# Scores of two heads in the halves of the array, more of the bias on TensorE, values three chunks behind, and an opening in pieces

## What was changed

Queries and keys are stored as two parts of four bytes each (fp32r: a rounded part and a rest) in place of three bf16 parts, and a score is 49 rows: three products of 16 rows and one row of the shift. The even head of a pair lies in rows 0 to 48, the odd one in rows 64 to 112, and their two matmuls follow each other. Six pairs a tile get their bias on TensorE in place of four. The values run three chunks behind the scores, and `prob` has four buffers. TensorE's loop goes over two batches a lap with all seven tiles written out in its body, in place of a loop over tiles, and the last three chunks of a lap are finished before the next lap begins. In the opening TensorE waits for three loads; the other weights count for the keys' loop. The table of positions goes to DRAM in rows of 476 numbers by GpSimd's queue, comes back whole as `strip`, and GpSimd copies it into `bias` in six pieces between its products. ScalarE's copy of a second part and VectorE's step for a third fall away, with the waits on them. The branch for shifted scores, which these inputs do not take, is fitted to the new layout (not shown).

```diff
 NC = NK // KC
 KT = NK // 2
 CONV = QT // 4
-PARTS = 6
-QPART = (0, 0, 1, 1, 0, 2)
-KPART = (0, 1, 0, 1, 2, 0)
-KROWS = PARTS * HD
-SHIFT = 3
+PARTS = 3
+QPART = (0, 0, 1)
+KPART = (0, 1, 0)
+PROW = (0, HD, 2 * HD + 1)
+SROW = 2 * HD
+KROWS = PARTS * HD + 1
+HALF = 64
+HPT = H // 2
...
+PIECES, PIECE = 16, 476
+STRIP = PIECES * PIECE
+STRIP_AT = POSN * POSN - FEAT + 1 - STRIP
...
-        qp = sb(early, "qp", [C, 3, U, QT], BF16)
-        r1 = sb(early, "r1", [C, U, QT], F32)
+        qp = sb(early, "qp", [C, 2, U, QT], F32R)
         xkv = sb(early, "xkv", [C, B * NK], F32)
-        zero_bf = sb(early, "zero_bf", [SHIFT * H * TOK // N, N], BF16)
+        zeros = sb(early, "zeros", [H * TOK // N, N], F32)
+        strip = sb(early, "strip", [KC, BROWS, POSN], F32)
         early.close()
-        SLOTS, PSLOTS = 3, 3
-        PE_PAIRS = (5, 11, 17, 23)
-        LAG = 2
+        SLOTS, PSLOTS = 3, 4
+        PE_PAIRS = (3, 8, 12, 17, 22, 26)
+        LAG = 3
-        kst = [sb(mid, f"kst{s}", [128, H, NK], BF16) for s in range(2)]
+        kst = [sb(mid, f"kst{s}", [128, HPT, NK], F32R) for s in range(2)]
-        qst = sb(mid, "qst", [128, NQ, H, QT], BF16)
+        qst = sb(mid, "qst", [128, NQ, HPT, QT], F32R)
...
             sp.dma_start(wq_sb[:], wq).then_inc(w_in, 16)
             sp.dma_start(srw_sb[:], srw.rearrange("t i o -> i t o")).then_inc(w_in, 16)
-            sp.dma_start(wkv_sb[:], wkv.rearrange("s i o -> i s o")).then_inc(w_in, 16)
-            for n, v in enumerate((srb, lng, lnb, pb)):
-                sp.dma_start(vecs[:, n:n + 1], v.rearrange("(a b) -> a b", b=1)).then_inc(w_in, 16)
-
-            src = bass.AP(posf.tensor, FEAT - 1, [[POSN, POSN], [-1, FEAT], [1, FEAT]])
-            sp.dma_start(pos_of.rearrange("k r q -> r k q"), src).then_inc(pos_out, 16)
-            sp.wait_ge(const_ready, 1)
+            sp.dma_start(vecs[:, 0:1], srb.rearrange("(a b) -> a b", b=1)).then_inc(w_in, 16)
+            sp.dma_start(wkv_sb[:], wkv.rearrange("s i o -> i s o")).then_inc(kv_w_in, 16)
+            for n, v in enumerate((lng, lnb, pb)):
+                sp.dma_start(vecs[:, n + 1:n + 2], v.rearrange("(a b) -> a b", b=1)).then_inc(kv_w_in, 16)
+            sp.wait_ge(const_ready, 8)
             for g in range(NG):
                 for j in range(GRP):
                     h = g * GRP + j
-                    sp.dma_start(pw_sb[j * VW:j * VW + HD, g, :], pw[h * HD:(h + 1) * HD, :]).then_inc(w_in, 16)
-            sp.wait_ge(pos_out, 16)
-            for a in range(2):
-                r0 = FEAT - 1 - 2 * (NC - 1) - a
-                sp.dma_start(bias[a * FEAT:(a + 1) * FEAT, :, :], pos_of[:, r0:r0 + BROWS, :]).then_inc(bias_in, 16)
+                    sp.dma_start(pw_sb[j * VW:j * VW + HD, g, :], pw[h * HD:(h + 1) * HD, :]).then_inc(kv_w_in, 16)
             sp.wait_ge(shift_set, 1)
-            sp.dma_start(shift.rearrange("s h t -> (s h t)").rearrange("(p n) -> p n", n=N), zero_bf[:]).then_inc(shift_out, 16)
+            sp.dma_start(shift.rearrange("h t -> (h t)").rearrange("(p n) -> p n", n=N), zeros[:]).then_inc(shift_out, 16)
             with nc.allow_non_contiguous_dma(reason="the biases, by partition"):
                 sp.dma_start(b1t[:], b1.rearrange("e (j p) -> p (e j)", p=128)).then_inc(bt_in, 16)
                 sp.dma_start(b2t[:], b2.rearrange("e p -> p e")).then_inc(bt_in, 16)
...
+            def load_k(s, at, done):
+
+                for i, part in enumerate(KPART):
+                    for e in range(2):
+                        src = k_parts[part, :, bass.ds(at, NK)].rearrange("(j e d) n -> e d j n", e=2, d=HD)
+                        row = HALF * e + PROW[i]
+                        sp.dma_start(kst[s][row:row + HD].bitcast(F32), src[e]).then_inc(done, 16)
+
+            def load_q(slot, n, done):
+
+                for e in range(2):
+                    for i, part in enumerate(QPART):
+                        src = q_parts[part, :, bass.ds(n * QT, QT)].rearrange("(j e d) n -> e d j n", e=2, d=HD)
+                        row = HALF * e + PROW[i]
+                        sp.dma_start(qst[row:row + HD, bass.ds(slot, 1)].rearrange("p a h n -> p (a h) n").bitcast(F32), src[e]).then_inc(done, 16)
+                    src = shift[:, bass.ds(n * QT, QT)].rearrange("(j e) n -> e j n", e=2)
+                    row = HALF * e + SROW
+                    sp.dma_start(qst[row:row + 1, bass.ds(slot, 1)].rearrange("p a h n -> p (a h) n").bitcast(F32), src[e:e + 1]).then_inc(done, 16)
+
...
             for b in range(B):
                 s = b % 2
                 if b >= 2:
                     sp.wait_ge(pv_done, CPT * NQ * (b - 1))
-                for i, part in enumerate(KPART):
-                    src = bass.AP(k_parts.tensor, part * C * B * NK + b * NK, [[B * NK, HD], [HD * B * NK, H], [1, NK]])
-                    sp.dma_start(kst[s][i * HD:(i + 1) * HD, :, :], src).then_inc(kv_in[s], 16)
+                load_k(s, b * NK, kv_in[s])
                 sp.dma_start(vst[s][:].rearrange("p c h w -> p (c h w)"), v_dram[b]).then_inc(kv_in[s], 16)
                 with sp.Fori(0, NQ) as qt:
                     n = qt + b * NQ
                     if b >= 1:
                         sp.wait_ge(pv_done, CPT * (n - NQ + 1))
-                    for i, part in enumerate(QPART):
-
-                        src = q_parts[part, :, bass.ds(n * QT, QT)].rearrange("(h d) n -> d h n", d=HD)
-                        sp.dma_start(qst[i * HD:(i + 1) * HD, bass.ds(qt, 1), :, :].rearrange("p a h n -> p (a h) n"), src).then_inc(q_dma, 16)
-                    sp.dma_start(qst[KROWS:KROWS + SHIFT, bass.ds(qt, 1), :, :].rearrange("p a h n -> p (a h) n"),
-                                 shift[:, :, bass.ds(n * QT, QT)]).then_inc(q_dma, 16)
-                    sp.wait_ge(q_dma, 16 * (PARTS + 1) * (n + 1))
+                    load_q(qt, n, q_dma)
+                    sp.wait_ge(q_dma, 32 * (PARTS + 1) * (n + 1))
                     sp.sem_inc(q_ready, 1)
             for g in range(NG):
                 sp.wait_ge(o_out[g], 16 * NT)
...
             nc.gpsimd.memset(v_sb[:], 0.0).then_inc(const_ready, 1)
-            pool.wait_ge(const_ready, 8)
+            nc.gpsimd.memset(pw_sb[:], 0.0).then_inc(const_ready, 1)
+            nc.gpsimd.memset(zeros[:], 0.0).then_inc(shift_set, 1)
+            src = bass.AP(posf.tensor, STRIP_AT + FEAT - 1, [[PIECE, PIECES], [-1, FEAT], [1, PIECE]])
+            pool.dma_start(pos_of.rearrange("p (s n) -> s p n", s=PIECES), src).then_inc(pos_out, 16)
...
-            with pool.Fori(0, NT // U) as i:
+            CUT = 12
+
+            def normal(i):
                 for u in range(U):
                     pool.wait_ge(rs_done, U * i + u + 1)
                     pool.wait_ge(conv_done, U * i + u + 1)
                     nc.gpsimd.tensor_tensor(xn[:, u], xm[:, u], rs[:, u], ALU.mult).then_inc(xn_done, 1)
+
+            def cut(first, n):
+                nc.gpsimd.tensor_copy(bias[:, bass.ds(first, n)], strip[:, bass.ds(first, n), 0:FEAT]).then_inc(bias_set, 1)
+
+            pool.wait_ge(pos_out, 16)
+            for a in range(2):
+                at = (FEAT - 1 - 2 * (NC - 1) - a) * POSN - STRIP_AT
+                span = (BROWS - 1) * POSN + FEAT
+                pool.dma_start(strip[a * FEAT:(a + 1) * FEAT].rearrange("p r q -> p (r q)")[:, 0:span],
+                               pos_of[:, at:at + span]).then_inc(bias_in, 16)
+            normal(0)
+            pool.wait_ge(bias_in, 32)
+            with pool.Fori(1, NT // U - 1) as i:
+                normal(i)
+                cut(CUT * (i - 1), CUT)
+            normal(NT // U - 1)
+            cut(CUT * (NT // U - 2), BROWS - CUT * (NT // U - 2))
...
             for s in range(2):
-                nc.gpsimd.memset(kst[s][KROWS:KROWS + SHIFT], 1.0).then_inc(ones_set, 1)
+                for e in range(2):
+                    nc.gpsimd.memset(kst[s][HALF * e + SROW:HALF * e + SROW + 1].bitcast(F32), 1.0).then_inc(ones_set, 1)
...
                     nc.scalar.activation(xkv[:, bass.ds((U * i + u) * CONV, CONV)], ps[:, u, 0:CONV], ACT.Identity,
                                          bias=vecs[:, 0:1]).then_inc(xkv_done, 1)
-                for u in range(U):
-                    act.wait_ge(r1_done, U * i + u + 1 + U)
-                    nc.scalar.activation(qp[:, 1, u], r1[:, u], ACT.Copy).then_inc(qm_done, 1)
...
                     nc.vector.tensor_tensor(xm[:, u], xt[:, u], ps[:, u, 0:QT], ALU.subtract).then_inc(xm_done, 1)
                 for u in range(U):
                     dve.wait_ge(qh_done, U * i + u + 1)
-                    dve.wait_ge(qm_done, U * i + u + 1)
-                    nc.vector.scalar_tensor_tensor(r1[:, u], ps[:, 4 + u, 0:QT], HD ** -0.5, qp[:, 0, u],
-                                                   ALU.mult, ALU.subtract).then_inc(r1_done, 1)
-                    nc.vector.tensor_reduce(q_max[:, bass.ds(U * i + u, 1)], qp[:, 0, u], AX.X, ALU.max,
```

(120 more changed lines are left out.)

48 lines of the change are left out of this document (21 added, 27 removed).

## The computation

```python
x = x + attention(ln_c(x))        # B=4, C=128, N=3136 tokens, 8 heads of 16
t = tokens(x)
t = t + experts(ln_t(t))          # E=8, two per token, hidden 512
...
def attention(x, Wq, Wkv, sr_w, sr_b, ln_g, ln_b, pos_emb, proj_w, proj_b):
    q = (x_q @ Wq)                                    # (B, 8, 3136, 16)
    xr = conv(x, sr_w, stride 2) + sr_b               # Nk = 784 keys
    x_kv = layernorm(xr) * ln_g + ln_b
    k, v = split(x_kv @ Wkv)                          # (B, 8, 784, 16)
    attn = einsum('bhnd,bhmd->bhnm', q, k) * scale
    bias = pos_emb[REL[..., 0], REL[..., 1]][:, :Nk]  # the same for all batches and heads
    attn = softmax(attn + bias)
    out = einsum('bhnm,bhmd->bhnd', attn, v)
    return out @ proj_w + proj_b
```

## Baseline

| | before |
|---|---|
| median of three runs | 2010.46 us |
| the profiled execution: its own time, its span | 2013.27 us, 2010.0 us |
| mean granted TensorE clock over the span | 0.860 |
| busy: PE, DVE, ACT, POOL | 75%, 66%, 60%, 29% |
| instructions | 34263 |

### One profiled run, no edit

How to read it: one execution, slowest core, us unless ns; L and a number is a source line. 1 busy time by engine, 2 the same in 40 slices (tenths; PEclk the granted TensorE clock), 3 DMA queues, 4 the chain that set the end, 5 groups by cost and what they waited for, 6 DMA issues and landing times. The chain is left out here.

```text
span 2010.0 us, 34263 instructions
## 1 busy us (share of the span) xinstructions
PE 1515.8 (75%) x8692; PEld 887.8 (44%) x8692; DVE 1324.9 (66%) x2123; ACT 1197.4 (60%) x1752; POOL 574.8 (29%) x596
## 2 busy tenths in 40 slices
PE   0776519999999999999999535545544999999823
PEld 0443303333333333333333223333334999999812
DVE  0444427888888888888888525554453788888767
ACT  0555408889888888888888502121122878878600
POOL 1122120000000000000000006676664677777700
PEclk9988859999999999999999856665555999999955
DMA  3533276412412241221000345555536555555499
GB/s 68 141 95 100 96 113 98 83 32 42 83 37 38 42 81 34 42 43 32 14 18 14 95 130 152 155 156 158 153 110 126 176 199 184 188 193 186 139 248 272
DMA packets 178748, 219.48 MB, mean 109 GB/s; under 512 B 37523, under 2 KB 156211, under 8 KB 178595
## 3 DMA queue, kind: packets, MB, share of 16 engines
q1 hardware_dynamic: 152883, 165.97, 33.3%
q0 software_dynamic: 17760, 40.17, 6.1%
q10 hardware_dynamic: 8064, 12.85, 2.0%
HBM read 108.42 MB, written 73.61 MB: 91 GB/s over the span
## 5 line engine op out<-in xcount | busy, mean ns | idle before, releaser
L947 DVE TENSOR_TENSOR sbias<-ps,bias 112x896 f32<-112x896 f32 x672 | 683.6, 1083 | 189.6 <-PE ps L1290 97.0
L749 ACT ACTIVATE prob<-sbias 112x896 f32<-112x896 f32 x672 | 625.0, 950 | 150.6 <-DVE sbias L947 109.1
L1290 PE MATMUL ps<-qst,kst 99*112 (+1 forms) x1568 | 405.9, 367 | 71.1 <-SPq L446 35.8
L1304 PE MATMUL ps<-prob,vst 112*32 112x448 f32 x3136 | 376.6, 552 | 1.2 <-ACT prob L749 1.2
L1290 PEld LDWEIGHTS ps<-qst,kst 99*112 99x112 bf16 x1568 | 171.8, 129 | 425.9 <-DVE sbias L947 193.5
L652 POOL DMA_INDIRECT y_dram<-yv,xb x219 | 257.9, 1178 | 119.0 <-issue 71.1
L623 POOL DMA_DIRECT2D o_dram<-ob x56 | 30.5, 544 | 840.8 <-ACT ob L735 840.8
L641 POOL DMA_INDIRECT rows<-rw,idx x224 | 223.6, 998 | 149.8 <-issue 118.8
L1335 PE MATMUL ps<-on,pw_sb 128*128 128x448 f32 x112 | 92.3, 980 | 153.5 <-DVE on L993 153.5
L1389 PE MATMUL ps<-x_r,w1c 128*128 128x384 f32 x584 | 169.0, 350 | 0.0
L1399 PE MATMUL ps<-h_r,w2c 128*128 128x384 f32 x584 | 167.4, 347 | 0.5 <-ACT yc L811 0.5
(11 more groups left out here) (187 smaller groups left out, 1828.2 us busy)
## 6 DMA issues: line engine op xcount, KB each, us to landing
w1c<-w1p SPq DMA_DIRECT2D x73, 512.0 KB, 2.9
qst<-q_parts SPq DMA_DIRECT2D x168, 112.0 KB
xb<-rows SPq DMA_DIRECT2D x73, 193.5 KB, 2.6
o_dram<-ob POOLq DMA_DIRECT2D x56, 224.0 KB, 2.2
on<-o_dram SPq DMA_DIRECT2D x28, 448.0 KB
bc<-r_dram SPq DMA_DIRECT2D x56, 224.0 KB
yt<-y_dram SPq DMA_DIRECT2D x28, 448.0 KB, 8.7
q_parts<-qp SPq DMA_DIRECT2D x84, 112.0 KB, 1.7
```

Source lines behind the costliest of these rows:

```text
L749: nc.scalar.activation(prob[:, q % PSLOTS, 2 * hp:2 * hp + 2, :], src, ACT.Exp).then_inc(exp_done, 1)
L947: nc.vector.tensor_tensor(sbias[:, slot], ps[0:KC, BANKS[slot]:BANKS[slot] + 2, 0:QT], bias_rows(qt, r).unsqueeze(1).broadcast_to([KC, 2, ...
L1290: mm = nc.tensor.matmul(to, kst[b % 2][0:KROWS + SHIFT, h, r * KC:(r + 1) * KC], qst[0:KROWS + SHIFT, bass.ds(qt, 1), h, :], start=True, s ...
L1304: mm = nc.tensor.matmul(ps[j * VW:(j + 1) * VW, 4 + g, 0:QT], vst[b % 2][:, r, GRP * g + j, :], prob[:, q % PSLOTS, j, :], start=(r == 0), ...
```

## A guess before measuring

The prediction took PE (TensorE) to bound attention before the change and ACT (ScalarE) after. Its sum: 2010 - 50 (attention) - 28 - 14 - 12 (before attention) = 1906 us, range 1865 to 1950.

## Measured

The kernel now needs 8.0% more time.

The changed kernel takes 2174.66 us (median of four runs, 2164.04 to 2181.3) against 2012.06 us for the kernel before on the same chip: a ratio of 1.0804, 95% interval 1.0776 to 1.0832. It was forecast to be faster, 1906 us; it is 8% slower.

The account below looks back on a forecast made before the run.

Parts of the forecast that it names:

- TensorE sets the pace before; it has less work after, 25.5 us a tile: Attention: PE, 95.6% busy before, sets the pace; with the change its work is 25.5 us a tile.
- the price of the scores side by side: Attention: a chunk's score matmuls, both heads in halves of the array, fall from 0.89 to 0.55 us on PE.
- The bias of six pairs, put at 5.3 us a tile: Attention: six pairs' bias on PE is 24 matmuls at about 0.22 us, 5.3 us a tile.
- ScalarE becomes the bound, 28.0 us a tile: Attention: ACT, near 26.2 us of work a tile, becomes the bound; with some idle time a tile takes 28.0 us.
- a saving of 50 us: Attention: 1.8 us saved in each of 28 tiles, 50 us in all.
- The clock stays at 1.00: Attention: the forecast time assumed PE's granted clock, 1.00 in this stage before, would not fall.
- the strongest way to the other side: Attention: clock at 1.2 GHz for a third of the stage, about 2115 us; slower by over 0.2% given 0.05.
- The opening gives 54 us: Before attention: 28 us from PE's first wait, 14 from the token loop, 12 from keys' loop and loads.
- The token loop: Opening: four ACT copies of 0.60 us a lap and DVE's step behind them go, 7 x 2 = 14 us saved.
- The first 28 us: Opening: PE's first matmul, waiting 48.4 us for weights, starts 28 us sooner, GpSimd's new wait counted in.
- The keys' loop: Before attention: together with the loads ahead of attention it gives about 12 us.
- the loads ahead of attention: Before attention: a 35.8 us wait, same bytes in rows twice as long; with the keys' loop about 12 us saved.

## Looking back

### Why the prediction was wrong

**The main cause.** The changed kernel is 8% slower because TensorE's granted clock, 1.00 in attention before, falls to 1.2 GHz once in nearly every tile and is 0.80 in the mean. The stall that brings it down is the new schedule's: pair 3 of each tile has its bias added on TensorE, so its PSUM slot is held until its exponential is done; values three chunks behind keep ScalarE waiting 3.73 us for a buffer just there; and TensorE idles 2.07 us once a tile. With that pair's bias left to VectorE and that of pair 6 put on TensorE, and nothing else touched, TensorE still waits 2.2 us a tile in all, but over 300 to 600 us never more than 0.5 us at a time; the clock in attention is 0.98 in place of 0.80, and the kernel takes 2005.5 us in place of 2174.7. That is 169 us, more than the whole loss against the kernel before; attention alone fell from 1059.2 to 886.0 us. What the values three chunks behind add to the stall is read from the trace; they were never moved alone.

**What makes the falls dear.** With the scores as two halves of 49 rows the clock stays down longer. The kernel before with the new schedule alone, its scores still of 99 rows, took 2132.6 us: the clock fell as often, 27 times, but was back in 4 to 8 us, where the changed kernel needed 4 to 45. The strongest sign of it is the kernel before with 49 of its 99 rows given to the scores and its loop written out: PE was 100% busy over 755 us, the clock stood at 0.50 throughout, and the kernel took 2722.5 us. It came back only at the loop's turn, while 24 matmuls of 112 rows ran with no scores between them.

**TensorE sets the pace before; it has less work after, 25.5 us a tile.** The first half was right, and so was the price of the scores side by side: put at 0.55 us a chunk, they took 0.59 at full clock, and the values 0.89. But the work hardly fell. By an estimate from these figures and those of the bias below it is 14 x 1.48 + 7.1 = 27.8 us a tile after and 14 x 1.78 + 3.5 = 28.4 before.

**The bias of six pairs, put at 5.3 us a tile.** Too small. Matmuls of the full height among matmuls in halves cost more than their columns: a chunk's scores with one such pair lasted 1.77 us and without one 0.59, so a pair costs 1.18 us and six cost 7.1. In the kernel before, the same four bias matmuls cost 0.83 us in three pairs of a tile (1.72 against 0.89) and 1.02 in the fourth, 3.5 us in all. Two more such pairs and the dearer form take back nearly all that the halves save (14 x 0.30 = 4.2 us). The timeline of the kernel with the pair moved shows the steps, 0.39 us from the scores to the first bias matmul, then 0.20 to 0.29 each, up to the next scores:

```profile
421.59 0.46 PE L1297 MATMUL ps<-qst,kst 49*112 49x448 f32 x2
...
421.98 0.46 PE L1302 MATMUL ps<-bias_r,ident_r 112*112 112x448 f32 x1
...
422.27 0.36 PE L1303 MATMUL ps<-bias_l,ident_r 112*112 112x448 f32 x1
...
422.68 0.36 PE L1303 MATMUL ps<-bias_l,ident_r 112*112 112x448 f32 x1
...
422.97 0.46 PE L1297 MATMUL ps<-qst,kst 49*112 49x448 f32 x2
...
423.36 0.96 PE L1313 MATMUL ps<-prob,vst 112*32 112x448 f32 x8
```

The Trainium skill says in TensorEngine Tiling (Array Packing), Key Properties, that a change of the tiling mode drains the engine first. The trace fits this: two pairs of scores in a row took 0.59 us up to the values and one alone takes 0.39, so that a second pair adds 0.20 and, by an estimate, the change of form about 0.19.

**ScalarE becomes the bound, 28.0 us a tile.** Wrong even at full clock. With pair 6 in place of pair 3 a tile took 31.1 us at a clock of 1.00, more than the 29.9 of the kernel before, with PE 93%, ACT 83% and DVE 74% busy. TensorE's 27.8 us of work are still more than ScalarE's 25.9 (249.6 us in 9.6 tiles), so the bound didn't pass over. Nor is any engine full: each waits for the others' buffers, ScalarE 3.3 us a tile for the values and 1.9 for the adds. The prediction divided busy times and allowed 1.8 us for waits. In place of a saving of 50 us, attention at nearly full clock still took 48 us more than before (886.0 against 837.9).

**The clock stays at 1.00.** This is the step that failed most. The falling clock was named as the strongest way to the other side, with the low clock in a third of the stage, 51 us a tile there and 2115 us in all, and was given 5%. It happened: 143 of 422 slices of 2.5 us, 34%, stood at the low level, and the kernel took 2174.7 us, 60 more than that way's own price, which counted a tile at full clock at 28.0 us and not at 31.1. The profile before held a warning that was passed by: one stall of 1.30 us at each tile's start, where the rings of buffers turn over. The new schedule cut it to 0.38 us and made another, of 2.07 us, three chunks later. And the row that the risk was read from, a clock of 0.63 with PE half busy, tells of a mean; what counts here is one stall of about 2 us in a tile with PE 91% busy. The Trainium skill describes a kindred oscillation in TensorE: Matmul & The Clock Gate, A second HAM failure mode: psum-queue depth-cycling (HAM is its name for what sets this clock), where "the PE micro-idles between MM groups frequently enough that HAM oscillates". The trace agrees that the clock goes up and down in that way, 27 times; here one idle stretch of 2.07 us a tile was enough for it.

**The opening gives 54 us.** The sum was right, and attention begins 56.7 us earlier, but in its parts that is luck. TensorE's first wait fell from 48.4 to 6.4 us, which is 42 us and not 28. The token loop, put at 14 us less, took 142.2 us against 140.7, so it gained nothing: its first two laps now hold waits for GpSimd of 5.6 and 8.2 us, where 3.8 and 3.9 stood before, and a later lap takes about 19.4 us against 20.3, not 2 us less. The first 28 us had counted GpSimd's new wait in, so the two terms together were put at 42 and gave 40.5. The keys' loop gained 13.8 us (69.5 to 55.7), and the loads ahead of attention 2.3 (35.8 to 33.5); the two were put at 12.

**What stays open.** With the halves but the old schedule the kernel took 2007.5 us: a stall of 1.58 us brought the clock down in nearly every tile, where one of 1.30 us did not in the kernel before. Whether 1.58 us would do so with scores of 99 rows wasn't tried. Nor is it known why the changed kernel's clock comes back at all where that of the kernel with 49 rows in series does not.

### What to carry to other kernels

When a change takes work off a TensorE that was full, look for the longest single stall that it leaves or makes, not for the busy share or the sum of the waits: here one stall of 2.07 us a tile cost 173 us of attention, and waits of 2.2 us a tile in pieces of at most 0.5 us left the clock up. Place work that holds a PSUM slot longer where the ring has slack, not at a turn where two rings of buffers meet (14 chunks over four buffers, 28 pairs over three slots): with four buffers of `prob` as with three, the first chunk of a tile takes the buffer of two chunks before. Scores in the two halves of the array saved 0.30 us a chunk at full clock, and after a fall the clock stayed low for longer; judge such matmuls by the granted clock of the stage first.

### What the runs showed of the hardware that was not expected

PE at 100% busy doesn't mean that the clock comes back. With scores of 49 rows in series it stood at 1.2 GHz for 755 us without an idle stretch; with scores of 99 rows, as many and of as many columns, it was at 2.4 GHz. More work of the same kind, of 49 rows, makes it worse: the same score matmuls issued twice took the changed kernel from 2174.7 us to 2537.7 at the least and 2689.0 in the median, and both heads in one half took it to 2825.7 us, while the work added would cost, by an estimate from the 0.59 and 0.89 us that a chunk's scores took side by side and in series, at most 0.6 us a chunk at full clock, 28 x 14 x 0.6 = 235 us in all.
